# TensorE sums the preceding chunk while a chunk is copied, and the tail edges move to the middle of a graph kernel

## The chip, the cores and the metric

The kernel runs on one core of one Trainium2 chip. The metric is the device time of one execution in microseconds (us). Below, a chunk is 512 edges, and "the last chunk" is chunk 414, the 415th of 415.

## What is computed

There are N = 12,500 nodes with 64 features each and E = 212,500 edges, sorted by their destination. All is float32.

```python
h = relu(layernorm(x))                                # 12500 x 64
msg = relu(concat([h[src], edge_attr]) @ W_pre + b_pre)  # 212500 x 128
z_sum = segment_sum(msg, dst); deg = segment_sum(1, dst)
z = z_sum / max(deg, 1)
out = x + where(deg > 0, relu(z @ W_up + b_up) + h, h)
```

Each edge fetches the row h[src] of its source node: 212,500 rows of 256 bytes from arbitrary places. This is the gather.

## The kernel before, in words

The edges are cut into 415 chunks of 512, four tiles of 128, and a tail of 20 edges. `x` is normalized first and written to a table `h_table` in DRAM; the first ten chunks gather from `x` and are normalized on the fly.

For each chunk, GpSimd (POOL) issues four indirect DMAs (line 460), one for each tile, into one of ten buffers `comb`; SyncE (SP) loads the 64 edge features into the other half of the buffer. In three chunks of each twenty the last tile is fetched instead by 128 single-row DMAs that SP and ScalarE (ACT) issue. Then TensorE (PE) turns the four tiles (`turn`, line 623, into a PSUM bank), VectorE (DVE) copies them to SBUF (`evacuate`, line 873; ACT does it at line 548 for the first 15 chunks), TensorE multiplies by W_pre (`multiply`, line 629), VectorE makes the message (line 879: bias and relu in one maximum), TensorE sums the messages with a 0/1 matrix (`sum_window`, line 639), and VectorE adds the result to a window of 64 nodes in the accumulator `acc` (`add_window`, lines 889 to 894: a reduction of the 0/1 matrix for the degrees, the add of the sums, the add of the degrees). The 0/1 matrix is `one_hot`, line 866.

The order on each engine is written out by hand; semaphores join the engines. A body of 20 chunks (`body`) runs once before a loop, nine times in a first loop and ten times in a second; between the two loops stand some checks of the destinations (lines 964 to 985). While TensorE turns chunk n, it multiplies n - 1 and sums n - 2. GpSimd may gather chunk n once chunk n - 10 has been turned.

Each ten chunks, 300 nodes are finished: VectorE copies their sums to `sums` (`stage`, line 915), TensorE multiplies these by W_up (`project`, lines 647 and 648), VectorE divides, applies the relu and adds x + h (`finish`, `project_done`, lines 900 to 908), and SP stores them. After the second loop come the chunks still in flight, the tail of 20 edges (gathered at line 488, turned at 703, copied by ScalarE at 582, multiplied at 706, made a message at 992, summed at 711, added at 1000 and 1001), and the last 500 nodes in two parts of 250: ScalarE stages them (line 553), TensorE projects them, VectorE finishes them, SP stores each (line 423).

## Time and profile before

| | |
|---|---|
| median of three runs | 2049.65 us (2048.5 to 2051.82) |
| the profiled execution's own time | 2046.8 us |
| its span, first to last instruction | 2045.0 us |
| mean granted TensorE clock | 0.771 |
| TensorE busy | 1404.3 us, 69% |
| VectorE busy | 1211.8 us, 59% |
| GpSimd busy | 1533.8 us, 75% |
| ScalarE busy | 57.6 us, 3% |

The profiled execution lies 1.8 us over its span and 2.85 us under the median. The granted clock is 1.00 when TensorE gets its full 2.4 GHz and 0.50 at 1.2 GHz. "Busy" leaves out the time between two instructions, which for GpSimd's indirect DMAs is filled with their issue. The rows below come from the views of the trace; times in them are us from the start of the span.

### The profile page before, as it was taken

The numbers are of one execution on the slowest core, as the hardware profiler recorded it, in microseconds if no ns is written. First come the engines' busy times: TensorE is split into PE (matmuls) and PEld (weight loads), VectorE is DVE, ScalarE is ACT, GpSimd is POOL, SyncE is SP. The second block draws the span as 40 slices with busy tenths as digits, with TensorE's granted clock in tenths as the row PEclk, the third lists the DMA queues.
The fourth block names the chain that finished last, engine by engine and source line by source line (L and its number), as shares of the span: only waits on it lengthen the run. The fifth ranks groups of instructions, "written<-read, shape, count | busy, mean of one in ns | idle before, by whom it ended". The sixth has DMA issues, their size and how long they took to land.

```text
span 2045.0 us, 46743 instructions
## 1 busy us (share of the span) xinstructions
PE 1404.3 (69%) x8994; PEld 1355.5 (66%) x8994; DVE 1211.8 (59%) x2991; ACT 57.6 (3%) x107; POOL 1533.8 (75%) x1612
## 2 busy tenths in 40 slices
PE   1876776776676677676657666667666676766666
PEld 0866676676676666676657666667666676766666
DVE  7855555655555555555656555565555655556565
ACT  6400000000000000000000000000000000000000
POOL 7777777777777777777777777777777777777774
PEclk9877777767768777777767787787777877677887
DMA  6423332333333333333323333332333323333321
GB/s 181 94 57 59 59 62 59 61 59 65 60 61 60 62 59 61 59 61 62 59 56 63 63 61 62 58 62 60 65 59 61 62 59 62 61 60 59 62 55 27
DMA packets 381003, 129.78 MB, mean 63 GB/s; under 512 B 353526, under 2 KB 353869, under 8 KB 380601
## 3 DMA queue, kind: packets, MB, share of 16 engines
q1 hardware_dynamic: 320692, 73.29, 17.0%
q0 software_dynamic: 51328, 52.63, 14.1%
q14 instruction: 305, 2.50, 0.4%
q10 hardware_dynamic: 8664, 1.13, 0.3%
q8 instruction: 14, 0.23, 0.0%
HBM read 120.45 MB, written 6.43 MB: 62 GB/s over the span
## 4 chain that ended last, share of the span: by engine, by line
POOL 67%; issue 22%; PE 3%; DMA 3%; DVE 2%; POOLq 1%; ACT 1%; DVEq 0%; SPq 0%; ACTq 0%
POOL comb L460 67%; DMA comb<-h_table,src_idx 3%; PE bank L623 1%; PE bank L629 1%; ACT nodes L525 1%; PE bank L639 1%; DVE stats L758 1%; POOLq L480 1%; POOLq L458 0%; DMA nodes<-in_x_dram 0%; PE bank L647 0%; PE bank L648 0%; DVE nodes L768 0%; DVE e_stats L758 0%; DVE acc L820 0%
## 5 line engine op out<-in xcount | busy, mean ns | idle before, releaser
L460 POOL DMA_INDIRECT comb<-h_table,src_idx x1543 | 1472.3, 954 | 470.9 <-issue 460.5
L623 PE MATMUL bank<-ident,comb 128*128 128x128 f32 x1660 | 343.4, 343 | 580.2 <-DMA comb<-h_table,src_idx 565.5
L623 PEld LDWEIGHTS bank<-ident,comb 128*128 128x128 f32 x1660 | 230.4, 175 | 624.5 <-issue 407.1
L629 PE MATMUL bank<-w_pre,comb_t 128*128 128x128 f32 x3320 | 616.5, 348 | 30.2 <-ACT comb_t L548 27.0
L629 PEld LDWEIGHTS bank<-w_pre,comb_t 128*128 128x128 f32 x3320 | 575.3, 260 | 33.1 <-issue 25.1
L639 PEld LDWEIGHTS bank<-onehot,msg 128*128 128x128 f32 x3320 | 553.7, 252 | 1.9 <-DVE msg L879 1.8
L639 PE MATMUL bank<-onehot,msg 128*128 128x64 f32 x3320 | 550.5, 325 | 1.4 <-DVE msg L879 1.4
L873 DVE COPY comb_t<-bank 128x512 f32<-128x512 f32 x400 | 275.9, 690 | 448.7 <-PE bank L623 435.6
L879 DVE TENSOR_TENSOR msg<-bank,b_neg 128x512 f32<-128x512 f32 x415 | 286.2, 690 | 209.9 <-PE bank L629 203.2
L889 DVE TENSOR_REDUCE deg_win<-onehot 128x64 f32<-128x256 f32 x415 | 244.0, 588 | 50.8 <-issue 10.2
L866 DVE TENSOR_TENSOR onehot<-iota,rel_cols 128x256 f32<-128x256 f32 x415 | 174.2, 420 | 54.4 <-issue 54.4
L892 DVE TENSOR_TENSOR acc<-acc,bank 128x64 f32 x415 | 89.1, 215 | 36.2 <-PE bank L639 35.2
L894 DVE TENSOR_TENSOR acc<-acc,deg_win 128x64 f32 x415 | 94.7, 228 | 4.7 <-issue 0.5
L582 ACT ACTIVATE comb_t<-bank 128x20 f32<-128x20 f32 x1 | 0.2, 188 | 1937.7 <-PE bank L703 1937.7
L647 PE MATMUL bank<-w_up,sums 128*75 128x65 f32 x324 | 51.3, 253 | 2.7 <-ACT sums L553 2.7
L648 PE MATMUL bank<-b_last,sums 128*75 128x65 f32 x324 | 50.8, 251 | 0.0
L460 POOL DMA_INDIRECT comb<-in_x_dram,first_idx x40 | 40.1, 1002 | 13.9 <-issue 11.9
L647 PEld LDWEIGHTS bank<-w_up,sums 128*75 128x75 f32 x324 | 40.6, 170 | 2.8 <-issue 2.8
L648 PEld LDWEIGHTS bank<-b_last,sums 128*75 128x75 f32 x324 | 40.3, 169 | 0.0
L460 POOL DMA_INDIRECT comb<-h_table,first_idx x20 | 19.6, 978 | 7.5 <-issue 4.9
L525 ACT ACTIVATE nodes<-nodes,shift,rstd 128x64 f32<-128x64 f32 x68 | 23.0, 425 | 3.3 <-DVE shift L788 3.3
L515 ACT ACTIVATE acc<-zeros 128x2257 f32<-128x2257 f32 (+4 forms) x10 | 23.0, 2311 | 0.0
(100 smaller groups left out, 174.3 us busy)
## 6 DMA issues: line engine op xcount, KB each, us to landing
comb<-h_table ACTq DMA_DIRECT2D x4332, 0.2 KB
comb<-in_edge_attr_dram SPq DMA_DIRECT2D x415, 128.0 KB
comb<-h_table SPq DMA_DIRECT2D x2964, 0.2 KB
comb<-h_table,src_idx POOLq DMA_INDIRECT x1543
x_part<-in_x_dram SPq DMA_DIRECT2D x40, 75.0 KB
h_part<-h_table SPq DMA_DIRECT2D x40, 75.0 KB
out_dram<-res SPq DMA_DIRECT2D x40, 75.0 KB
nodes<-in_x_dram SPq DMA_DIRECT2D x3, 768.0 KB, 10.1
```

Source lines behind the costliest of these rows:

```text
L460: pool.indirect_dma_start(out=comb[k][:, j, 0:D], out_offset=None, in_=table[:, :], in_offset=bass.IndirectOffsetOnAxis(ap=index[:, j:j + ...
L623: last = pe.transpose(ps_t[k % 2][:, j * P:(j + 1) * P], comb[k][:, j, :], ident[:, :])
L629: last = pe.matmul(ps_m[k % 2][:, j * F:(j + 1) * F], comb_t[k % 2][:, j, :], w_pre[:, :], start=True, stop=True)
L639: last = pe.matmul(ps_w[k % 2][:, 0:WIN], msg[k % 2][:, j, :], onehot[k % U][:, j, :], start=(j == 0), stop=(j == J - 1))
L647: pe.matmul(o, own[:, 0, q, :], w_up[:, :], start=True, stop=False)
L648: last = pe.matmul(o, own[:, 1, q, :], b_last[:, :], start=False, stop=True)
L866: dve.tensor_tensor(onehot[k % U][:, :, :], iota[:, 0:WIN].unsqueeze(1).broadcast_to([P, J, WIN]), rel.unsqueeze(2).broadcast_to([P, J, WI ...
L873: dve.tensor_copy(comb_t[k % 2][:, :, :], ps_t[k % 2][:, :].rearrange("p (j e) -> p j e", j=J)).then_inc(evacuated, 1)
L879: dve.tensor_tensor(msg[k % 2][:, :, :], ps_m[k % 2][:, :].rearrange("p (j f) -> p j f", j=J), b_neg[:, :].unsqueeze(1).broadcast_to([P, J ...
L889: dve.tensor_reduce(deg_win[:, :], onehot[k % U][:, :, :].rearrange("p j w -> p w j"), AX.X, ALU.add).then_inc(deg_summed, 1)
L892: dve.tensor_tensor(z, z, ps_w[k % 2][:, 0:WIN], ALU.add).then_inc(added, 1)
L894: dve.tensor_tensor(deg, deg, deg_win[:, :], ALU.add).then_inc(deg_added, 1)
```

## The change

The change has three parts.

1. **The order in the pipeline.** While chunk n is turned, nothing of n - 2 is left: TensorE turns n, sums n - 1, multiplies n; VectorE copies n, adds the window of n - 1, makes the message of n. Within each ten chunks (u % 10), `stage` moves from 7 to 6, the projection from 8 to 6 and `finish` from 9 to 8; `stage` and `finish` now stand ahead of the copy.
2. **The tail.** Its gather stands ahead of GpSimd's bodies, and its other steps between the two loops, with a copy on VectorE in place of ScalarE's, in buffers and a bank of their own.
3. **The last nodes.** They are finished as 400 (four groups of 100) and 100, and TensorE reads their sums straight from `acc`; ScalarE's staging goes. The 400 need all chunks but the last two, the 100 need all.

```diff
         MP, MORE, LAST = 100, (4, 1), 2
@@ TensorE @@
             for n in range(FIRST):
...
                 turn(n, n % RING, n // RING + 1)
-                if n == 1:
+                if n >= 1:
+                    sum_window(n - 1, n - 1)
+                else:
                     pe.wait_ge(rel_cols_done, 4)
                     pe.wait_ge(weights_in, 16 * 4)
-                if n >= 1:
-                    multiply(n - 1, n - 1)
-                if n >= 2:
-                    sum_window(n - 2, n - 2)
+                multiply(n, n)
...
                         turn(n, k % RING, uses)
-                    multiply(n - 1, k - 1)
-                    sum_window(n - 2, k - 2)
-                    if u % (2 * U) == U + 3:
+                    sum_window(n - 1, k - 1)
+                    multiply(n, k)
+                    if u % (2 * U) == U + 1:
                         pe.wait_ge(staged, SB // 2 * i + (u // (2 * U) + 1))
-                        project(FP, FS)
+                        project(groups_of_sums(sums, FP, FS), FP, FS)
...
             pe.wait_ge(flag_ready, 1)
+
+            pe.wait_ge(tail_in, 16 * 4)
+            pe.wait_ge(tail_h_in, 16)
+            pe.transpose(ps_tail_t, tail_comb[:, :], ident[0:TAIL, 0:TAIL]).then_inc(tail_turned, 1)
+            pe.wait_ge(tail_evacuated, 1)
+            pe.matmul(ps_tail_m, tail_comb_t[:, :], w_pre[:, :], start=True, stop=True).then_inc(tail_multiplied, 1)
+            pe.wait_ge(tail_msg_ready, 1)
+            pe.matmul(ps_tail_w, tail_msg[:, :], tail_onehot[:, :], start=True, stop=True).then_inc(tail_summed, 1)
+            pe.wait_ge(tail_added, 2)
             with pe.Fori(MIDDLE, BODIES) as i:
                 body(i)
 
-            pe.wait_ge(tail_in, 16 * 4)
-            multiply(CHUNKS - 1, CHUNKS - 1)
-            pe.wait_ge(tail_h_in, 16)
-            pe.transpose(ps_t[CHUNKS % 2][:, 0:TAIL], tail_comb[:, :], ident[0:TAIL, 0:TAIL]).then_inc(turned, 1)
-            sum_window(CHUNKS - 2, CHUNKS - 2)
-            pe.wait_ge(evacuated, DONE)
-            pe.matmul(ps_m[CHUNKS % 2][0:TAIL, 0:F], comb_t[CHUNKS % 2][:, 0, 0:TAIL], w_pre[:, :], start=True, stop=True
-                      ).then_inc(multiplied, 1)
+            pe.wait_ge(added, CHUNKS - LAST)
+            pe.wait_ge(deg_added, CHUNKS - LAST)
+            pe.wait_ge(upd_made, LOOP_FIN)
+            project(sums_of(MORE0[0], MP, MORE[0]), MP, MORE[0], more_ps[0])
             sum_window(CHUNKS - 1, CHUNKS - 1)
-            pe.wait_ge(msg_ready, DONE)
-            pe.wait_ge(added, CHUNKS - 1)
-            pe.matmul(ps_w[CHUNKS % 2][:, 0:WIN], msg[CHUNKS % 2][0:TAIL, 0, :], tail_onehot[:, :], start=True, stop=True
-                      ).then_inc(summed, 1)
-
-            pe.wait_ge(upd_made, LOOP_FIN)
-            for e in range(EXTRA):
-                pe.wait_ge(staged, LOOP_FIN + e + 1)
-                project(NP, 2, more_sums[e], more_ps[e])
+            pe.wait_ge(added, CHUNKS)
+            pe.wait_ge(deg_added, CHUNKS)
+            project(sums_of(MORE0[1], MP, MORE[1]), MP, MORE[1], more_ps[1])
@@ VectorE @@
                     one_hot(n, k)
+                    if u % (2 * U) == U + 3:
+                        finish(2 * i + u // (2 * U), u // (2 * U), i + 1)
+                    if u % (2 * U) == U + 1:
+                        stage(2 * i + u // (2 * U), n - 1)
                     evacuate(n, k)
-                    if u % (2 * U) == U + 2:
-                        stage(2 * i + u // (2 * U), n - 2)
-                    message(n - 1, k - 1)
-                    add_window(n - 2, k - 2)
-                    if u % (2 * U) == U + 4:
-                        finish(2 * i + u // (2 * U), u // (2 * U), i + 1)
+                    add_window(n - 1, k - 1)
+                    message(n, k)
```

The order of the instructions at the three places that matter follows. First TensorE at the end of the kernel before: from the last turn to the last projection (`comb` buffers, `bank` is PSUM, `msg` and `onehot` make a window's sum; a branch closes the loop).

```order
L623 MATMUL bank0<-ident,comb4 128x128 x4
L627 REGISTER_ALU
L629 MATMUL bank3<-w_pre,comb_t1 128x128 x4
L639 MATMUL bank4<-onehot2,msg0 128x64 x4
L697 REGISTER_ALU
L697 COMPARE_AND_BRANCH
L629 MATMUL bank2<-w_pre,comb_t0 128x128 x4
L703 MATMUL bank1<-ident,tail_comb 128x20
L639 MATMUL bank5<-onehot3,msg1 128x64 x4
L706 MATMUL bank3<-w_pre,comb_t1 20x128
L639 MATMUL bank4<-onehot4,msg0 128x64 x4
L711 MATMUL bank5<-tail_onehot,msg1 128x64
```

And the same place in the changed kernel (its line 615 turns, 621 multiplies, 631 sums, 638 and 639 project).

```order
L615 MATMUL bank0<-ident,comb4 128x128 x4
L631 MATMUL bank5<-onehot3,msg1 128x64 x4
L619 REGISTER_ALU
L621 MATMUL bank2<-w_pre,comb_t0 128x128 x4
L700 REGISTER_ALU
L700 COMPARE_AND_BRANCH
L638 MATMUL bank6<-w_up,acc 100x65
L639 MATMUL bank6<-b_last,acc 100x65
...
L631 MATMUL bank4<-onehot4,msg0 128x64 x4
L638 MATMUL bank1<-w_up,acc 100x65
```

Behind the last turn stood two products with W_pre, three sums and the tail's three operations, then eight projecting matmuls; now there stand one sum, one product, eight projecting matmuls, one sum and two projecting matmuls.

Next VectorE at the end of the changed kernel, from the copy of the last chunk on (868 copies, 884 to 889 add a window, 874 makes a message, 895 to 903 finish nodes).

```order
L868 COPY comb_t0<-bank0 128x512 [waits multiplied,turned]
L878 REGISTER_ALU
L878 TENSOR_LOAD base_ok
L878 ISA x2
L884 TENSOR_REDUCE deg_win<-onehot3 128x64 [waits onehot_ready,deg_added,added]
...
L874 TENSOR_TENSOR msg0<-bank2,b_neg 128x512 [waits multiplied]
...
L884 TENSOR_REDUCE deg_win<-onehot4 128x64 [waits onehot_ready,deg_added,added]
...
L895 TENSOR_SCALAR deg_max<-bank6 100x4 [waits projected,res_ready,more_xh_made]
...
L895 TENSOR_SCALAR deg_max<-bank1 100x1 [waits projected,more_ready]
```

The window of chunk 413 is now added between the copy and the message of chunk 414; the `finish` of the loop's last 300 nodes, which stood among these steps, is two chunks earlier.

Last GpSimd ahead of its first body in the changed kernel (its line 461 gathers, 476 gathers the tail).

```order
L461 DMA comb3<-h_table,first_idx 128x64 x4
L461 DMA comb4<-h_table,first_idx 128x64 x4
L476 DMA tail_comb<-h_table,tail_src 20x64
L461 DMA comb5<-h_table,src_idx0 128x64 x4
```

Before, that one DMA stood behind the last of all gathers; now each gather from chunk 15 on has it ahead of it.

## Rows read from the trace of the kernel before

**Rows 1.** The page: GpSimd's part of the engine line, and the chain of waits.

```profile
PE 1404.3 (69%) x8994; PEld 1355.5 (66%) x8994; DVE 1211.8 (59%) x2991; ACT 57.6 (3%) x107; POOL 1533.8 (75%) x1612
POOL 67%; issue 22%; PE 3%; DMA 3%; DVE 2%; POOLq 1%; ACT 1%; DVEq 0%; SPq 0%; ACTq 0%
```

**Rows 2.** Waits: who waited for whom, us in total, times, longest.

```profile
POOL comb L460 <- issue: 477.3, 1564, 0.3
POOL comb L460 <- PE bank L623: 11.3, 37, 0.3
...
PE bank L693 <- DVE outside L978: 8.8, 1, 8.8
```

**Rows 3.** Line 460 from 400 to 740 us: durations ns, first and last start.

```profile
L460 POOL DMA_INDIRECT comb<-h_table,src_idx x271: 940/944/1223, 400.0 to 739.7; - x136
```

**Rows 4.** Timeline of the head: start, duration, instruction [idle before it].

```profile
66.57 1.06 PE L623 MATMUL bank<-ident,comb 128*128 128x128 f32 x4
...
83.12 0.94 POOL L460 DMA_INDIRECT comb<-h_table,src_idx  x1 [0.30 <-issue]
```

**Rows 5.** Timeline of the end, 2018 to 2042 us.

```profile
2018.41 1.91 PE L629 MATMUL bank<-w_pre,comb_t 128*128 128x128 f32 x8
...
2024.65 0.22 PEld L647 LDWEIGHTS bank<-w_up,sums 128*75 128x75 f32 x2
...
2025.03 0.94 POOL L460 DMA_INDIRECT comb<-h_table,src_idx  x1 [0.30 <-issue]
...
2025.65 0.30 PE L648 MATMUL bank<-b_last,sums 128*75 128x65 f32 x2
...
2026.27 0.89 POOL L488 DMA_INDIRECT tail_comb<-h_table,tail_src  x1 [0.30 <-issue]
...
2027.61 0.63 PE L623 MATMUL bank<-ident,comb 128*128 128x128 f32 x4 [1.66 <-DMA comb<-h_table,src_idx]
2028.08 1.06 PE L629 MATMUL bank<-w_pre,comb_t 128*128 128x128 f32 x8
2028.28 0.69 DVE L873 COPY comb_t<-bank 128x512 f32<-128x512 f32 x1 [2.10 <-PE bank L623]
...
2028.97 1.00 PE L639 MATMUL bank<-onehot,msg 128*128 128x64 f32 x8
2029.17 0.69 DVE L879 TENSOR_TENSOR msg<-bank,b_neg 128x512 f32<-128x512 f32 x1 [0.20 <-PE bank L629]
...
2030.00 0.60 DVE L889 TENSOR_REDUCE deg_win<-onehot 128x64 f32<-128x256 f32 x1
...
2030.85 0.23 PE L703 MATMUL bank<-ident,tail_comb 20*128 20x20 f32 x1
...
2031.33 0.16 DVE L900 TENSOR_SCALAR deg_max<-bank 75x4 f32<-75x4 f32 x1
...
2032.19 0.42 DVE L908 TENSOR_TENSOR res<-upd,xh 75x256 f32<-75x256 f32 x1
...
2033.26 1.10 PE L639 MATMUL bank<-onehot,msg 128*128 128x64 f32 x8 [0.82 <-DVE msg L879]
...
2035.40 0.23 DVE L894 TENSOR_TENSOR acc<-acc,deg_win 128x64 f32 x1
...
2036.39 0.20 DVE L1001 TENSOR_TENSOR acc<-acc,tail_onehot 20x64 f32 x1
...
2039.50 0.16 DVE L900 TENSOR_SCALAR deg_max<-bank 125x2 f32<-125x2 f32 x1 [2.90 <-PE bank L648]
...
2041.87 0.29 DVE L908 TENSOR_TENSOR more_res<-upd,more_xh 125x128 f32<-125x128 f32 x1
```

**Rows 6.** Busy time by window: PE, PEld, DVE, ACT, POOL, granted clock, DMA share, GB/s.

```profile
2025.00:2030.00 5.00, 3.34 (x37) 3.23 (x36) 2.56 (x7) 0.00 (x0) 1.84 (x2) 1.00 0.09 14
2035.00:2040.00 5.00, 2.55 (x12) 2.58 (x13) 1.38 (x8) 1.13 (x2) 0.00 (x0) 0.52 0.01 3
...
2043.00:2043.50 0.50, 0.00 (x0) 0.00 (x0) 0.00 (x0) 0.00 (x0) 0.00 (x0) 0.50 0.37 83
```

## What the change was forecast to do

> **What bounds the kernel now.** I read the page first, then the waits, then the timelines of the end and the head. The page has the chain of waits on GpSimd for 67% and on "issue" for 22% [rows 1]. The waits say what this issue is: 1564 gaps of at most 0.3 us between indirect DMAs, 477.3 us in all; behind TensorE GpSimd waits 37 times for 0.3 us at most, which is the same gap, so it never really waits for a free buffer [rows 2]. From 400 to 740 us its 271 gathers start over 339.7 us, one each 1.258 us, with a median duration of 0.944 us and a longest of 1.223 [rows 3]. A body of 20 chunks has 77 of them (80 less three fetched row by row), so 96.9 us, or 4.84 us a chunk, and from the first to the last gather nothing but GpSimd sets the time. The reader should see that a shorter path from a landed chunk to its window is worth nothing for 414 chunks, and everything for the last.
>
> The end is then the second thing to read. The last gather of a chunk starts at 2025.03, the last turn at 2027.61, and the last result is made at 2041.87 + 0.29 = 2042.16 [rows 5]; the span ends at 2045.0. These 17.4 us behind the turn are the kernel's drain. TensorE's granted clock is 1.00 in 2025 to 2030 and 0.52 in 2035 to 2040 [rows 6].
>
> **The tail's gather on GpSimd.** It moves from behind the last gather (2026.27) to ahead of chunk 15. The number of DMAs stays. So the last gather of a chunk now starts where the tail's did: 2026.27 in place of 2025.03, and everything behind it is 1.24 us later [rows 5]. This is the one cost that nothing hides. Its inputs were loaded before the table was stored, so I give its wait nothing.
>
> **The pipeline's order in the loops.** Each chunk has the same blocks. At full clock a turn takes 0.63, a product 1.06, a sum 1.00; the copy of 0.69 starts 0.04 behind the turn and is over when the sum has been issued (0.89 us from product to sum) [rows 5]. The product thus waits 0.1 us at most. With 2.7 us of work in 4.84, this and the 0.69 us message that the next sum needs are covered by the wait for the next landing. `finish` and `stage`, now ahead of a copy, stand in the same idle time. Value: 0. If the cover went, the next item would be TensorE's own sum (a rival below).
>
> **The head.** Chunk 15's first gather (83.12) needs chunk 5 turned, which is over at 66.57 + 1.06 = 67.63: 15.5 us to spare [rows 4]. The new order can add to a head chunk at most the copy and the message, 1.4 us, because these now lie inside its iteration; over five chunks 7 us. Value 0, bounds 0 and 0.
>
> **The middle.** TensorE already stands 8.8 us there for the checks, without a trace in GpSimd's waits [rows 2]. The tail's turn, copy, product, message, sum and adds come on top: between their first and last instruction lay 5.7 us at the end (2030.85 to 2036.59) with two chunks' work among them [rows 5], so 2 to 5.7 us. GpSimd may run nine chunks ahead, 43 us. Value: 0, at most 14.5 us of those 43 used up.
>
> **The end, step by step, at full clock** (rows of [rows 5], moved by 1.24):
> - last turn at 2028.85; VectorE copies 2029.52 to 2030.21; TensorE sums chunk 413 meanwhile, until 2030.35;
> - the product of 414 from 2030.27 to 2031.33; VectorE reduces and adds the window of 413 (0.60 and twice 0.23, one starting a little before the other ends) until 2031.3;
> - the message, 0.69, until 2032.1. TensorE has been given eight projecting matmuls over 100 nodes first. Over 75 nodes they took 2024.65 to 2025.95, 1.3 us; a product's block with 128 columns takes 0.11 for each of its 8 passes against 0.0675 for each of 16 here, so 100 columns take about 0.088 (an estimate between the two), 1.4 us: from 2031.15 to 2032.55. They cost 0.45 us over the message;
> - the sum of 414, 1.10, until 2033.7, and two adds until 2034.15;
> - finishing the 400: 75 nodes in four groups took 2031.33 to 2032.61, 1.28 us, and more partitions do not lengthen it; until 2035.4. The last 100's projection (4 passes, 0.4 us) is hidden by that. Their finish has one group in place of two: 2039.50 to 2040.51 would be the old one's 1.0, I take 0.85: until 2036.25;
> - the last store. It took 2.84 us from the last add to the end of the span. In its window of 2043.0 to 2043.5 the DMA engines are 37% busy and move 83 GB/s [rows 6]: 64 KB take 0.77 us. For 25.6 KB at that rate it is 0.31, so 2.4 us: 2038.6.
>
> That is 6.4 us less than 2045.0. What went: two products and two sums fewer between turn and end, the tail, the staging by ScalarE, and half of the last finish.
>
> The Trainium skill, "DMA: Bandwidth & Descriptors", section "Why a DMA increments its semaphore by 16 and not by 1", says that such a DMA is spread over the largest number of engines up to 16 that divides both sides' slowest dimension: 5 for 125 partitions, 10 for 100. The 37% share in the window is 6 of 16 engines, which agrees roughly with 5. By that rule the last store's data would take about 0.2 us rather than 0.3, and the sum would be 6.5.
>
> **The same at half clock.** A product takes 1.91 in place of 1.06 [rows 5], so 0.85 more for each block on the path: the sum of 413, the product, the sum of 414 make 2.55; the turn 0.43 (1.06 against 0.63 [rows 4, 5]); the sixteen projecting passes double, 1.3 more. Together 4.3: the end is at 2042.9, 2.1 us before the profile's. But the profile had the full clock until 2035 [rows 6]. Kernel before at half clock would have five such blocks between its last turn and its last add, about 4 us more, 2049.0. So like against like the gain is 6.4 at one level and 6.1 at the other. For the handovers by semaphore that I have not priced I take off 0.4 and forecast -5.8 us.
>
> **From the profile to the median.** The profiled execution took 2046.8, so by the rows 2040.4 with the full clock. The median is 2.85 us longer; I put the gain on it: 2049.65 - 5.8 = 2043.9 us, 0.28% less.
>
> **Rivals.**
> - **The clock takes most of it.** The changed kernel has its last projection of the loop three chunks before the end in place of one, so TensorE comes to the last turn after lighter work and is at half clock there, where the kernel before came at full. Then 2.1 less 0.4: 2048.0, no change. For it: TensorE's idle gaps before a landing are up to 1.66 us here, and the clock fell to 0.52 behind the last sums, while VectorE and ScalarE had the tail's steps [rows 5, 6]. Against it: the phase differs from run to run, so a median sees both levels on both sides. The Trainium skill, "TensorE: Matmul & The Clock Gate", section "What's actually happening", has the throttled state as the default and activity as what releases it. The rows agree in direction, and by it a shorter drain has more of its work before the release.
> - **Slower: TensorE at 1.2 GHz becomes the bound.** At half clock a chunk takes up to 1.06 + 1.91 + 1.91 = 4.9 us, with projections 5.1, and with one chunk less in flight the wait for a message has no other block to cover it. That is 0.26 over GpSimd's 4.84. At full clock it is 2.8. It decides once s x 5.1 + (1 - s) x 2.8 = 4.84, so with 89% of the time at half clock, a mean granted clock under 0.56; the trace has 0.771. At half clock throughout: 0.26 x 400 = 104 us, 2148; in a partial form some 2055. Speaks for it: only that the depth is what hid it. Against: 43 us of gathers ahead absorb any short stretch.
> - **The gather's pace shifts.** One gather each 1.258 us is 0.014 more than the median's 0.944 and the 0.3 of issue [rows 2, 3]; over the 1543 gathers of the bodies (80 + 19 x 77) that is 22 us of gathers that took longer than usual, for a reason that no row names. A different timing of VectorE and SP could make it half as much again, +11: 2054.9; or half as much, 2032.9.
> - **The change does in the loop what it says and nothing follows**: this is part of the forecast, not against it.
>
> **How the numbers follow.** Forecast 64%, its own range 2041 to 2045.5. Clock 22%. TensorE as the bound 4%. Gather's pace 10%, split to both sides. The measurement can tell 0.2%, 4.1 us, so faster is under 2045.55 and slower above 2053.75. Faster: the forecast's 0.64 less 0.04 at its upper edge, and 0.05 of the pace: 0.65. Slower: 0.03 of TensorE, 0.04 of the pace: 0.07. The rest is the same: 0.28. The three runs before already lie 3.3 us apart. The range of 8 in 10 is 2040.5 to 2049.5: it takes in the full-clock sum and most of the clock's rival.
>
> **What would show it.** Gathers at 1.25 to 1.26 us a piece from 83 us on, the last one about 1.2 us later than before; GpSimd still without waits over 0.3 us; TensorE's stall in the middle 2 to 6 us longer; from last turn to last result 7.4 us at full clock or 11.7 at half, where it was 14.6; ScalarE with two instructions fewer behind the loop. Wrong would be a last turn later than 2030, a body longer than 97 us, GpSimd waiting for a turn, or a drain over 12 us.

## The result and the profile after

| | before | after |
|---|---|---|
| median | 2050.78 us (7 runs, 2048.5 to 2051.82) | 2043.32 us (7 runs, 2037.28 to 2046.22) |
| ratio after to before | | 0.9962, 95% interval 0.9952 to 0.9972 |
| profiled execution: own time, span | 2046.8, 2045.0 us | 2042.93, 2041.1 us |
| mean granted clock | 0.771 | 0.743 |

The kernel is faster by 0.38%, some 7.5 to 8 us; 5.8 were forecast. The profile of before stands 4 us under its median, the profile of after 0.4 under its own, so the two profiles differ by only 3.9 us.

The page of after, as [rows 1] for before:

```profile
PE 1518.4 (74%) x8998; PEld 1410.6 (69%) x8998; DVE 1216.9 (60%) x2993; ACT 57.3 (3%) x104; POOL 1531.7 (75%) x1612
...
POOL 61%; issue 21%; PE 8%; DMA 6%; DVE 2%; ACT 1%; POOLq 1%; DVEq 0%; SPq 0%
```

GpSimd still carries the chain. TensorE is busy for 114 us more with four matmuls more, at a lower clock. The waits, beside [rows 2] (who waited for whom, total us, times, longest):

```profile
POOL comb L461 <- issue: 473.6, 1552, 0.3
...
DVE msg L874 <- PE bank L621: 306.9, 375, 7.1
DVE acc L887 <- PE bank L631: 59.7, 177, 2.9
...
POOL comb L461 <- PE bank L615: 14.9, 49, 0.3
...
PE bank L687 <- DVE outside L972: 6.7, 1, 6.7
```

VectorE waits for the product before a message 375 times, 306.9 us in all (302 times and 203.2 us before), and GpSimd, which sets the time, still never waits over 0.3 us for a turn. In the middle the checks' stall is 6.7 us, and the tail follows:

```profile
1068.96 0.29 PE L694 MATMUL bank<-ident,tail_comb 20*128 20x20 f32 x1 [0.42 <-DVE n_outside L975]
...
1071.70 0.21 DVE L991 TENSOR_TENSOR acc<-acc,tail_onehot 20x64 f32 x1
...
1072.26 1.11 PE L615 MATMUL bank<-ident,comb 128*128 128x128 f32 x4 [0.94 <-DVE acc L991]
```

From the tail's turn to the next chunk's turn it is 3.3 us. Now the end (timeline: start, duration, instruction, idle before it):

```profile
2025.28 0.94 POOL L461 DMA_INDIRECT comb<-h_table,src_idx  x1 [0.30 <-issue]
...
2027.69 1.09 PE L615 MATMUL bank<-ident,comb 128*128 128x128 f32 x4 [0.80 <-DMA comb<-h_table,src_idx]
2028.36 1.83 PEld L631 LDWEIGHTS bank<-onehot,msg 128*128 128x128 f32 x8
...
2028.82 0.69 DVE L868 COPY comb_t<-bank 128x512 f32<-128x512 f32 x1 [0.87 <-PE bank L615]
...
2030.18 2.02 PE L621 MATMUL bank<-w_pre,comb_t 128*128 128x128 f32 x8
...
2032.23 0.69 DVE L874 TENSOR_TENSOR msg<-bank,b_neg 128x512 f32<-128x512 f32 x1 [1.34 <-PE bank L621]
...
2034.60 1.91 PE L631 MATMUL bank<-onehot,msg 128*128 128x64 f32 x8
2036.65 0.22 DVE L887 TENSOR_TENSOR acc<-acc,bank 128x64 f32 x1 [2.92 <-PE bank L631]
...
2038.91 0.23 DVE L903 TENSOR_TENSOR more_res<-upd,more_xh 100x64 f32<-100x64 f32 x1
```

The last turn starts at 2027.69 and the last result is there at 2039.14, a drain of 11.45 us; in [rows 5] it was 2027.61 to 2042.16, 14.55. The message is made at 2032.9, but TensorE holds the sum until 2034.5, while it projects the 400 nodes at half clock: what the prediction priced at 0.45 us over the message is 1.6 here. The clock by window (the last three numbers: granted clock, DMA share, GB/s), beside [rows 6]:

```profile
2025.00:2030.00 5.00, 4.20 (x20) 3.93 (x20) 2.77 (x7) 0.00 (x0) 0.94 (x1) 0.50 0.13 29
2030.00:2035.00 5.00, 5.00 (x28) 5.00 (x28) 1.88 (x5) 0.00 (x0) 0.00 (x0) 0.50 0.02 3
```

### The profile page after: what moved, and what is told of

It is laid out like the page before. It is cut to its first block, busy times and chain, and to the rows that moved or that the text cites. A ratio compares the mean times of both kernels' runs of the same rounds, so it can differ in the third digit from the quotient of the medians.

```text
span 2041.1 us, 46748 instructions
## 1 busy us (share of the span) xinstructions
PE 1518.4 (74%) x8998; PEld 1410.6 (69%) x8998; DVE 1216.9 (60%) x2993; ACT 57.3 (3%) x104; POOL 1531.7 (75%) x1612
## 3 DMA queue, kind: packets, MB, share of 16 engines
q0 software_dynamic: 51328, 52.63, 12.2%
## 4 chain that ended last, share of the span: by engine, by line
POOL 61%; issue 21%; PE 8%; DMA 6%; DVE 2%; ACT 1%; POOLq 1%; DVEq 0%; SPq 0%
POOL comb L461 61%; DMA comb<-h_table,src_idx 6%; PE bank L621 3%; PE bank L615 2%; PE bank L631 2%; ACT nodes L526 1%; DVE stats L751 1%; POOLq L487 0%; PE bank L638 0%; PE bank L639 0%; POOLq L459 0%; DMA nodes<-in_x_dram 0%; DVE comb_t L868 0%; DVE e_stats L751 0%; DVEq L878 0%
## 5 line engine op out<-in xcount | busy, mean ns | idle before, releaser
L621 PE MATMUL bank<-w_pre,comb_t 128*128 128x128 f32 x3320 | 655.0, 359 | 53.3 <-ACT comb_t L549 27.3
L615 PE MATMUL bank<-ident,comb 128*128 128x128 f32 x1660 | 355.3, 353 | 430.2 <-DMA comb<-h_table,src_idx 417.9
L631 PEld LDWEIGHTS bank<-onehot,msg 128*128 128x128 f32 x3320 | 562.4, 255 | 44.9 <-DVE msg L874 41.3
L631 PE MATMUL bank<-onehot,msg 128*128 128x64 f32 x3320 | 581.6, 336 | 13.8 <-DVE msg L874 13.3
L615 PEld LDWEIGHTS bank<-ident,comb 128*128 128x128 f32 x1660 | 245.9, 181 | 490.2 <-issue 386.3
L874 DVE TENSOR_TENSOR msg<-bank,b_neg 128x512 f32<-128x512 f32 x415 | 287.0, 692 | 316.4 <-PE bank L621 306.9
L638 PE MATMUL bank<-w_up,sums 128*75 128x65 f32 x320 | 57.4, 276 | 0.0
L639 PE MATMUL bank<-b_last,sums 128*75 128x65 f32 x320 | 56.5, 273 | 0.0
L638 PEld LDWEIGHTS bank<-w_up,sums 128*75 128x75 f32 x320 | 49.8, 197 | 0.0
L639 PEld LDWEIGHTS bank<-b_last,sums 128*75 128x75 f32 x320 | 45.6, 192 | 0.0
L910 DVE COPY sums<-acc 128x600 f32 (+1 forms) x40 | 19.9, 498 | 0.0
```

The source lines that it names most:

```text
L615: last = pe.transpose(ps_t[k % 2][:, j * P:(j + 1) * P], comb[k][:, j, :], ident[:, :])
L621: last = pe.matmul(ps_m[k % 2][:, j * F:(j + 1) * F], comb_t[k % 2][:, j, :], w_pre[:, :], start=True, stop=True)
L631: last = pe.matmul(ps_w[k % 2][:, 0:WIN], msg[k % 2][:, j, :], onehot[k % U][:, j, :], start=(j == 0), stop=(j == J - 1))
L638: pe.matmul(o, own[:, 0, q, :], w_up[:, :], start=True, stop=False)
L639: last = pe.matmul(o, own[:, 1, q, :], b_last[:, :], start=False, stop=True)
L874: dve.tensor_tensor(msg[k % 2][:, :, :], ps_m[k % 2][:, :].rearrange("p (j f) -> p j f", j=J), b_neg[:, :].unsqueeze(1).broadcast_to([P, J ...
```

## The experiments

Each ratio is to the kernel before on the same chip. All but two keep the whole computation; the two with half of the gathers leave part of it out. A profile is of one execution, a ratio is from all of them.

### One part of the change at a time

The new order alone, on the kernel before:

```diff
-                    multiply(n - 1, k - 1)
-                    sum_window(n - 2, k - 2)
-                    if u % (2 * U) == U + 3:
+                    sum_window(n - 1, k - 1)
+                    multiply(n, k)
+                    if u % (2 * U) == U + 1:
...
             pe.wait_ge(tail_in, 16 * 4)
-            multiply(CHUNKS - 1, CHUNKS - 1)
             pe.wait_ge(tail_h_in, 16)
...
-            sum_window(CHUNKS - 2, CHUNKS - 2)
```

> The kernel before with the new order of the pipeline alone: turn n, sum n - 1, multiply n; the tail and the last nodes stay at the end as they were. The theory of the prediction (nothing in the loops, only the end counts): between the last turn and the last add one product, one sum and the 1.7 us finish of 300 nodes go, about 3.3 us at either clock, so 2047.5 us, a ratio of 0.9984. The rival, that the order itself costs in the loops because TensorE has less in flight: the same or slower than before, and GpSimd's waits for a turn grow over 0.3 us.

Measured: 2044.47 us against 2048.77, ratio 0.9983 (0.9974 to 0.9992), 3.5 us less. That is the number forecast for it, but the profile shows another make-up of it. The drain did not get shorter against the first profile of before: 14.6 us (2025.65 to 2040.23), at half clock; there it was 14.55, at full clock until 2035. What was less is the time up to the last gather. More on this below.

The tail in the middle alone:

```diff
+            pool.wait_ge(tail_in, 16 * 4)
+            pool.indirect_dma_start(
+                out=tail_comb[:, 0:D], out_offset=None, in_=h_table[:, :],
...
             def gather_body(i, with_rows):
...
-            pool.wait_ge(tail_in, 16 * 4)
-            pool.indirect_dma_start(
-                out=tail_comb[:, 0:D], out_offset=None, in_=h_table[:, :],
```

> The kernel before with the tail in the middle alone, old order, last 500 nodes still staged as 250 and 250. The theory: the last gather of a chunk moves back by 1.24 us, the end loses the tail's message and two adds, 1.0 to 1.5 us; together 0 (between -0.3 and +0.3), 2050.7 us. TensorE's stall in the middle grows by 2 to 3 us and GpSimd does not wait for it. The rival, that the stall in the middle reaches GpSimd: slower by what the stall grows, 2 to 5 us.

Measured: 2048.47 us, ratio 1.000 (0.999 to 1.001). The two sides cancel, as expected: the first gather of the bodies is at 84.2 us in place of 83.1, and the drain is 13.5 us (2030.62 to 2044.16), at full clock until 2035, in place of 14.55. Line 696 is here the first product of the checks:

```profile
POOL comb L465 <- PE bank L626: 11.6, 38, 0.3
...
PE bank L696 <- DVE outside L980: 8.8, 1, 8.8
```

TensorE's wait for the checks is the 8.8 us of [rows 2] again, the tail's steps behind it take 3.3 us, and none of it reaches GpSimd.

The last nodes alone:

```diff
-            for e in range(EXTRA):
-                pe.wait_ge(staged, LOOP_FIN + e + 1)
-                project(NP, 2, more_sums[e], more_ps[e])
+            pe.wait_ge(added, DONE)
+            pe.wait_ge(deg_added, DONE)
+            project(sums_of(MORE0[1], MP, MORE[1]), MP, MORE[1], more_ps[1])
```

> The kernel before with the last nodes alone changed: 400 and 100, projected straight from the accumulator; old order, the tail at the end. The theory: ScalarE's staging (0.7 us), the first projection of 250 nodes behind the last add (2.1 us, now ahead of it) and a shorter store (0.4) go, TensorE's sum of the last chunk is held up by 0.6; about -3.2 us, 2047.6 us. With the other two parts this adds up to 6.5 to 7.5. The rival, that the store and not the chain before it ends the run: under 1 us.

Measured: 2044.27 us, ratio 0.9982 (0.9973 to 0.9992), 3.7 us less. The drain is 11.3 us (2030.85 to 2042.15), at full clock until the last 2 us, against 14.55, 3.3 less, and from the last result to the end of the span it takes 1.9 us in place of 2.8.

The changed kernel again, measured together with these three:

> The changed kernel once more. 2043.3 us, 7.5 less than before. Its second profile: from the start of the last turn to the last result 7.4 us if TensorE has the full clock there and 11.5 if it has half of it (11.45 in the first profile, at half); the last turn 1 to 2 us either side of 2028.

Measured: 2040.64 us, ratio 0.9966 (0.9953 to 0.9979). The three parts alone make 1.7, 0.0 and 1.8 thousandths less, together 3.5; all at once 3.4. So they add up, within the intervals of a thousandth, and nothing of them cancels. The drain of this profile is 8.95 us (2027.30 to 2036.25), 2.5 less than in the first profile of the same code, with the clock at the one level for a part and at the other for the rest (busy time of PE, PEld, DVE, ACT, POOL, then granted clock, DMA share, GB/s):

```profile
2027.00:2032.00 5.00, 4.70 (x30) 4.73 (x31) 2.59 (x6) 0.00 (x0) 0.00 (x0) 0.66 0.01 3
2032.00:2037.00 5.00, 2.16 (x21) 1.92 (x19) 2.57 (x11) 0.00 (x0) 0.00 (x0) 0.83 0.09 20
```

The same code thus ends at 0.50 in one execution and at 0.66 and 0.83 in another, and 2.5 us hang on that.

### All profiles side by side: the stream and the drain

The new order alone gained 3.5 us though its drain was no shorter. So I read the stream of the 1543 body gathers and the drain in every profile (five of the last six rows belong to kernels that are described further down). "Drain" is from the last turn's start to the end of the last result.

| profile | order | first gather | last gather | stream | drain | clock in it |
|---|---|---|---|---|---|---|
| before | old | 83.1 | 2025.0 | 1941.9 | 14.55 | full, then 0.52 |
| tail only | old | 84.2 | 2028.1 | 1943.9 | 13.5 | full, then 0.66 and half |
| nodes only | old | 83.1 | 2028.4 | 1945.3 | 11.3 | full, half from 2040 on |
| order only | new | 82.7 | 2023.0 | 1940.3 | 14.6 | half |
| after | new | 84.7 | 2025.3 | 1940.5 | 11.45 | half |
| after again | new | 84.6 | 2024.8 | 1940.3 | 8.95 | 0.66, 0.83 |
| after, third time | new | 83.8 | 2024.8 | 1941.1 | 8.95 | 0.66, 0.83 |
| last nodes by 125 | new | 83.7 | 2025.2 | 1941.5 | 9.7 | 0.50, 0.84 |
| unread products | new | 83.3 | 2024.7 | 1941.4 | 8.4 | 1.00, 0.86 |
| three more edits | new | 82.0 | 2021.3 | 1939.3 | 11.8 | half |
| the same with unread products | new | 82.1 | 2023.3 | 1941.2 | 9.2 | full |
| two more edits and unread products | new | 82.0 | 2020.0 | 1938.0 | 8.4 | full |

Old order: 1941.9 to 1945.3, mean 1943.7. New order: 1938.0 to 1941.5, mean 1940.4. The two groups don't overlap, and 3.3 us lie between their means, though the three profiles of the old order differ by as much among themselves. It is not in the gaps: by the waits, those of before come to 477.3 + 11.3 = 488.6 us [rows 2], those of after to 473.6 + 14.9 = 488.5. It is in the durations. Here is the kernel before with the last nodes alone, that is with the old order (shortest, median and longest in ns, first and last start):

```profile
L456 POOL DMA_INDIRECT comb<-h_table,src_idx x1543: 940/944/1515, 83.1 to 2028.4; - x193
```

And the same line of the kernel with the new order alone:

```profile
L460 POOL DMA_INDIRECT comb<-h_table,src_idx x1543: 940/944/1240, 82.7 to 2023.0; - x193
```

The medians are equal and the longest differ. Over 1.31 us there are 3, 6 and 5 gathers in the profiles of the old order and none in the nine of the new. GpSimd's busy time says the same of all of them: 1533.8, 1535.7 and 1535.9 us in the old order, 1531.3 to 1532.2 in the six of the new that keep the same 1612 instructions. One such place in before (timeline: start, duration, instruction, idle before it):

```profile
1307.14 0.42 DVE L908 TENSOR_TENSOR res<-upd,xh 75x256 f32<-75x256 f32 x1
1307.20 1.51 POOL L460 DMA_INDIRECT comb<-h_table,src_idx  x1 [0.31 <-issue]
1307.48 0.41 DVE L866 TENSOR_TENSOR onehot<-iota,rel_cols 128x256 f32<-128x256 f32 x1
```

The slow gather begins 0.06 us behind the start of `finish`'s last instruction (`res`), and the one-hot of the next chunk follows at once. In the new order `finish` stands behind the one-hot, and the copy follows it. The same meeting in the kernel with the new order alone:

```profile
229.92 0.42 DVE L905 TENSOR_TENSOR res<-upd,xh 75x256 f32<-75x256 f32 x1
229.99 1.17 POOL L460 DMA_INDIRECT comb<-h_table,src_idx  x1 [0.30 <-issue]
230.26 0.68 DVE L870 COPY comb_t<-bank 128x512 f32<-128x512 f32 x1
```

The twelve profiles of the table make this a regularity. Twelve gathers of the old order begin 0.05 to 0.10 us behind the start of a `res`; each takes 1.48 to 1.53 us. Seventeen of the new order do; each takes 1.14 to 1.19. In the two places shown the gather ends 0.82 us behind the one-hot (1307.89) in the old order, and 0.82 us behind `res` (230.34) in the new. All 14 gathers over 1.31 us begin while VectorE runs `res`, and those that do cost 3.5 to 4.1 us over the usual 0.944 in a profile of the old order and 0.8 to 1.8 in one of the new, in the means 2.5 us of the 3.3.

It also tells what the long gathers of [rows 3] are. In before, 183 of the 1543 body gathers begin while VectorE runs a one-hot, a `res`, an `xh` or a `stage` (the first three read two tensors in SBUF, the last copies one from SBUF to SBUF). These take 15.4 us more than 0.944 each; the other 1360 together take 0.3 us more. In after it is 12.2 us for 171 and 2.1 for 1372. The 7540 gathers of the twelve profiles that begin while VectorE is idle take 0.944 us in the mean and at most 0.972.

A rival is the fetching of instructions: queue 14, which brings them, moves 305 packets in before and 265 in the kernels with the new order (page, part 3). But the slow gather at 239.34 in before, 1.52 us, has no packet of that queue from 8.9 us ahead of its start to 14.8 us behind it, and it too begins 0.06 us behind a `res`. No run moved these instructions of VectorE alone, so what in the chip joins the two engines is not shown.

### Where the cover of the loops is taken away

If each chunk has two gathers in place of four, GpSimd's pace (2.5 us a chunk, twice 1.258 [rows 3]) is no longer what the rest hides behind. Both kernels, the one before and the changed one, with the same edits (the changed one also has a wait of ScalarE for the flag of the checks):

```diff
-                        gather((U + u) % RING, h_table, src_idx[k][:, u % (2 * U), :],
-                               ROW_J if with_rows and u in ROW_U else J)
+                        gather((U + u) % RING, h_table, src_idx[k][:, u % (2 * U), :], 2)
...
-            with act.Fori(1, BODIES) as i:
-                for r in range(ROW_TILES):
-                    fetch_tile(i, r)
```

> The kernel before with half of the gathers in the bodies left out (tiles 2 and 3 of a chunk keep what an earlier chunk left, no single-row fetches), so that GpSimd needs 2.5 us a chunk and is no longer the bound. What bounds then is VectorE with 2.9 to 3.0 us a chunk; TensorE needs 2.2 at full clock and gets it. About 1250 us. It is the measure for the next.

> The changed kernel with the same gathers left out (and one wait of ScalarE for the flag added, which orders a later load). This takes away the cover of the loops. The theory of the prediction: a chunk's order now has copy, product and message in one row, so VectorE waits for the product in each chunk: 0.1 to 0.6 us a chunk slower than the one before, 40 to 240 us in all. The rival, that the new order is no worse in itself (the sum fills the copy): within 20 us of it.

Measured, one execution of each: 1242.41 us with the old order, 1457.76 with the new, 215 us more, or 0.54 us for each of the 400 chunks of the bodies. That lies in the 40 to 240 us that my theory gave and far from the "within 20" of its rival. The waits of the new order (who waited for whom, total us, times, longest), and a chunk of it:

```profile
POOL comb L462 <- PE bank L614: 266.2, 143, 12.4
...
PEld bank L630 <- DVE msg L875: 189.1, 336, 1.3
DVE msg L875 <- PE bank L620: 175.2, 397, 7.1
...
701.29 1.10 PE L630 MATMUL bank<-onehot,msg 128*128 128x64 f32 x8 [0.35 <-DVE msg L875]
...
702.23 1.15 PE L620 MATMUL bank<-w_pre,comb_t 128*128 128x128 f32 x8
...
703.42 0.69 DVE L875 TENSOR_TENSOR msg<-bank,b_neg 128x512 f32<-128x512 f32 x1 [0.38 <-PE bank L620]
...
704.16 0.55 PE L630 MATMUL bank<-onehot,msg 128*128 128x64 f32 x3 [0.35 <-DVE msg L875]
```

From sum to sum it is 2.87 us here, in a stretch with no `finish` and no `stage`; in such a stretch of the old order a chunk took 2.40 (copies at 700.62, 703.03, 705.43). Over a body of 20, with `finish`, `stage` and the index loads, it is about 67 us against 57, or 3.4 us a chunk against 2.8. VectorE waits for the product 397 times and TensorE for the message 336 times; with the old order the first of the two cost 17.1 us in 19 times and the second is not among the twelve largest. GpSimd waits for turns in both, 266.2 us with the new order and 110.8 with the old. So the shorter pipeline has a price, and under the full gathers it is hidden: 3.4 us are 70% of 4.84. Both ran at a granted clock of 0.94; what a chunk costs at half clock without its cover was not measured.

### The clock at the end

Unread products behind the blocks of the second half's loop, and nothing else:

```diff
-            def body(i):
+            def body(i, fill=False):
...
+                    if fill:
+                        for _ in range(4):
+                            pe.matmul(bank[7][:, 0:P], w_pre[:, :], ident[:, :], start=True, stop=True)
...
             with pe.Fori(MIDDLE, BODIES) as i:
-                body(i)
+                body(i, True)
```

> The changed kernel with four products more, that nothing reads, behind each chunk's product in the second half, 0.9 us at full clock and 1.8 at half; they keep TensorE from standing still before a landing. If the clock at the end costs what the prediction says: the granted clock of the second half rises from 0.74 to 0.9 or more, the drain behind the last turn is 7.4 us in nearly each run in place of up to 11.5, and the median falls by 2 to 3 us to 2041. If the clock follows something else it stays at 0.74, and TensorE, with 6.5 us of work a chunk at half clock, becomes the bound: 2100 us or more.

Measured: 2039.50 us, ratio 0.9964 (0.9951 to 0.9976), where 2041 us was expected; it was measured together with the kernel of the next section. The window of 1800 to 2000 us of this kernel (busy time of PE, PEld, DVE, ACT, POOL, clock, DMA share, GB/s):

```profile
1800.00:2000.00 200.00, 154.69 (x1211) 146.21 (x1210) 116.68 (x270) 0.00 (x0) 151.66 (x159) 0.94 0.28 60
```

The same window of after:

```profile
1800.00:2000.00 200.00, 156.24 (x884) 145.32 (x882) 114.63 (x268) 0.00 (x0) 151.62 (x159) 0.70 0.28 60
```

TensorE makes 37% more matmuls in slightly less busy time, at 0.94 in place of 0.70, and GpSimd's gathers keep their pace (159 in both). The drain, at full clock until about its last 3 us (1.00 in 2026 to 2031, 0.86 in 2031 to 2036), begins and ends here:

```profile
2027.26 0.63 PE L615 MATMUL bank<-ident,comb 128*128 128x128 f32 x4 [1.78 <-DMA comb<-h_table,src_idx]
...
2030.45 0.28 PEld L638 LDWEIGHTS bank<-w_up,acc 128*100 128x100 f32 x2
...
2031.94 1.06 PE L631 MATMUL bank<-onehot,msg 128*128 128x64 f32 x8
...
2035.40 0.23 DVE L906 TENSOR_TENSOR more_res<-upd,more_xh 100x64 f32<-100x64 f32 x1
```

8.4 us, of which the last unread products take 0.89 (2029.56 to 2030.45) in front of the projections: 7.5 without them by this subtraction, where the prediction had 7.4. As a time of the whole kernel the gain over the changed one is not resolved: 0.9964 against 0.9960 to 0.9966. What the clock is worth at the end shows in the drains (11.45, 8.95, 8.95 without, 8.4 with). The kernel of the next section, which has no unread products and ends with 375 and 125 nodes, takes 2.8 us more.

### The partitions of the last store

The last nodes as 375 and 125 in place of 400 and 100:

```diff
-    MP, MORE, LAST = 100, (4, 1), 2
+    MP, MORE, LAST = 125, (3, 1), 2
```

> The changed kernel with the last nodes as 375 (three groups of 125) and 125. The prediction put the last store's gain on its size; the Trainium skill's rule on how many DMA engines a store is spread over would give 5 for 125 partitions and 10 for 100, so here 25 rows on each of 5 engines, 0.45 us, against 10 rows on each of 10, 0.2. Theory: the rest is equal (12 large matmuls of 125 columns for 16 of 100), within 0.5 us of the changed kernel, 2043.5; in the trace the last store's packets run over 0.45 us and the DMA engines are some 31% busy in it.

Measured: 2042.27 us, ratio 0.9973 (0.9963 to 0.9983). From the last result to the end of the span it is 2.3 us, where the eight profiles with a last store of 100 partitions have 1.9. A window of a quarter of a microsecond in its last store (last three numbers: clock, DMA share, GB/s):

```profile
2038.50:2038.75 0.25, 0.00 (x0) 0.00 (x0) 0.00 (x0) 0.00 (x0) 0.00 (x0) 0.50 0.39 88
```

Two such windows in the last store of after:

```profile
2039.25:2039.50 0.25, 0.00 (x0) 0.00 (x0) 0.00 (x0) 0.00 (x0) 0.00 (x0) 0.50 0.58 118
2039.50:2039.75 0.25, 0.00 (x0) 0.00 (x0) 0.00 (x0) 0.00 (x0) 0.00 (x0) 0.50 0.72 161
```

In these windows a store of 125 partitions keeps 0.39 of the 16 engines busy, that is 6, and one of 100 partitions 0.58 to 0.72, that is 9 to 11. The Trainium skill, "DMA: Bandwidth & Descriptors", section "Why a DMA increments its semaphore by 16 and not by 1", gives the rule by which it is 5 engines for the one and 10 for the other. The trace agrees roughly, with 6 and 9 to 11. The store of 125 also has a quarter more bytes. From the store of before, with 125 partitions and twice the bytes (2.5 to 2.8 us in the profiles that have it), I estimate 0.1 us for them, so that some 0.3 of the 0.4 us are left for the partitions; it is one profile against eight.

### Three more edits, and two of them with the unread products

Three more edits on the changed kernel: ScalarE fetches the tail's 20 rows one by one on its own queue, so that GpSimd has no gather for it; the indices of the last head chunks are loaded ahead of the table's stores; and the 400 nodes are finished before VectorE reduces the last window.

```diff
-            pool.wait_ge(tail_in, 16 * 4)
-            pool.indirect_dma_start(
-                out=tail_comb[:, 0:D], out_offset=None, in_=h_table[:, :],
...
+                for p, off in zip(range(first, first + 10), offs):
+                    act.dma_start(tail_comb[p:p + 1, 0:D].bitcast(mybir.dt.uint8),
...
+            load_first_idx(2)
             for g, (first, past) in enumerate(PIECES):
...
-            add_window(CHUNKS - 1, CHUNKS - 1)
             dve.wait_ge(more_xh_made, 2)
...
                 if e:
+                    add_window(CHUNKS - 1, CHUNKS - 1)
                     dve.wait_ge(more_ready, e)
```

> The changed kernel with three more pieces taken out of what the profiles show on the path: the tail's 20 source rows are fetched one by one by ScalarE's queue, so GpSimd has one indirect DMA less (1.24 us); VectorE finishes the 400 nodes ahead of the last window's adds, while TensorE still sums (0.3 to 0.5 us); the sources of chunks 10 to 14 are loaded ahead of the stores of the table (GpSimd stood 2.8 us for them, the stores may end nearly as late: 0 to 1 us). If the time is the gather's stream plus the drain, all three count: 1.6 to 2.7 us less than the changed kernel in the same call, and the drain from last turn to last result is 7.9 at full and 11.0 at half clock. If something else bounds, nothing is seen.

> The one before with the unread products in the second half as well, which kept the full clock to the end in one profile. If that holds, the drain is 8.0 us (0.9 of it the last unread products) where it would be 7 to 11: on average 1 to 2 us less than the one before. If the unread products also cost something in the loops, no less.

> The changed kernel as it is, as the measure for the other two in this call: 0.9964 of the kernel before. A third profile of its end: drain 8 to 11.5 us.

Measured together: 2039.97 us, ratio 0.9956 (0.9944 to 0.9968); with the unread products 2038.66, 0.9950 (0.9937 to 0.9964); the changed kernel 2040.59, 0.9960 (0.9948 to 0.9972). The three edits brought 0.6 us where I expected 1.6 to 2.7, and the intervals overlap. The head did what it should. The first gather from the finished table, with the edits:

```profile
56.79 0.94 POOL L463 DMA_INDIRECT comb<-h_table,first_idx  x1 [1.96 <-DMA h_table<-nodes]
```

The same one in after:

```profile
57.84 0.94 POOL L461 DMA_INDIRECT comb<-h_table,first_idx  x1 [2.83 <-DMA first_idx<-in_src_dram]
```

It waits for the table's store now and no longer for its indices, and the bodies begin at 82.0 in place of 83.8. The miss is in the drain: 11.8 us at half clock and 9.2 at full, where 11.0 and 8.0 were expected. VectorE at the end of the kernel with the unread products:

```profile
2031.67 0.42 DVE L912 TENSOR_TENSOR more_res<-upd,more_xh 100x256 f32<-100x256 f32 x1
2032.43 0.58 DVE L893 TENSOR_REDUCE deg_win<-onehot 128x64 f32<-128x256 f32 x1 [0.33 <-issue]
...
2033.15 0.23 DVE L898 TENSOR_TENSOR acc<-acc,deg_win 128x64 f32 x1
2034.17 0.16 DVE L904 TENSOR_SCALAR deg_max<-bank 100x1 f32<-100x1 f32 x1 [0.79 <-PE bank L643]
```

Finishing the 400 first was a mistake of mine. The reduction of the last window needs only the one-hot and had run while TensorE projected (2030.79 in the kernel with unread products alone); now it and the 0.33 us for its address stand on the path, and so does the projection behind them. So the third edit is taken back, and the other two stay with the unread products:

> The changed kernel with what helped so far: the tail's 20 rows fetched by ScalarE's queue, the sources of chunks 10 to 14 loaded ahead of the table's stores, the unread products in the second half; VectorE's order at the end as in the changed kernel, because in the two runs before the finish of the 400 ahead of the last window pushed the window's reduction (0.6 us) and its load of an address (0.3) behind it. Then the drain is 8.4 us at full clock (9.2 with the other order), the last gather starts at the same place as in those two, and the median is 0.5 to 1 us less than theirs: 0.9945 of the kernel before. If the gather's own pace decides, which differs by some us from run to run, no difference to them is seen.

Measured: 2037.04 us against 2048.68, ratio 0.9938 (0.9925 to 0.9952), 12.7 us less than the kernel before, where 0.9945 was expected. The drain is 8.4 us again; its end:

```profile
2022.62 0.63 PE L619 MATMUL bank<-ident,comb 128*128 128x128 f32 x4 [1.33 <-DMA comb<-h_table,src_idx]
...
2026.14 0.59 DVE L893 TENSOR_REDUCE deg_win<-onehot 128x64 f32<-128x256 f32 x1 [0.22 <-issue]
...
2030.76 0.22 DVE L912 TENSOR_TENSOR more_res<-upd,more_xh 100x64 f32<-100x64 f32 x1
```

It is the fastest version that ran. Its interval overlaps that of the changed kernel only from 0.9948 to 0.9952, and the two were not measured together, so I call it probably, not surely, faster than the changed one; against the kernel before it is clear. The last gather was expected where it was in the two before it (2021.3 and 2023.3) and starts at 2020.0, at the end of the shortest stream of the table, so a part of the 12.7 us may lie in how the gathers fell and not in the edits.

## Why the prediction was right or wrong, point by point

The forecast was 2043.9 us, 2043.32 was measured; the sign, the range (2040.5 to 2049.5) and the likeliest case held. The number came out so close because misses of both signs met in it.

**Right.**
- The tail's gather, 1.24 us ahead of the stream: with the tail alone the first body gather starts at 84.2 in place of 83.1, and nothing is gained.
- The loops' own work and the head: 0 was forecast for both, and GpSimd has no wait over 0.3 us for a turn.
- The middle: 2 to 5.7 us more for TensorE, hidden. It is 3.3 us, with the wait for the checks 6.7 in place of 8.8.
- The drain: 7.4 us at full clock and 11.7 at half were forecast. Measured are 8.4 less the 0.89 of unread products, so 7.5, and 11.45.

**Missed: "The pipeline's order in the loops. Value: 0."** For what I priced there, the chunk's own work, this holds: without cover the new order costs 0.54 us a chunk, and under the full gathers none of it is seen. But the stream of gathers is 3.3 us shorter in the mean with the new order (nine profiles against three). The step that failed is the one by which `finish` and `stage` "stand in the same idle time" and cost nothing: it asked only whether GpSimd would wait for VectorE's results, and not whether VectorE's instructions make a gather itself longer. By the twelve profiles they do, and with `finish` behind the one-hot the longest of these meetings are gone, 2.5 of the 3.3 us. I had named 22 us of gathers that took longer than usual "for a reason that no row names", and put their shift among the rivals with 10%, half of it to either side. A small piece of that rival, on its fast side, came. The sum of 22 was also too high, for it took the gaps as 0.300 us where they are 0.305: 8 us are gaps, and 12 to 19 us, by profile, are long gathers.

**Missed: like against like in the clock.** I wrote that "a median sees both levels on both sides" and took the gain as nearly the same at either. In the profiles it was not so. The three of the old order came to the last turn at full clock, and of the six of the new order without unread products three had half clock throughout and the other three changed between the levels. So the clock's rival came in part: with drains of 11.45, 8.95 and 8.95 us, mean 9.8, against 7.5 at full, it took 2.3 us of the 7.1 that the drain could have given. Three profiles against six show a tendency at the end; over the whole kernel it is clear, for the mean granted clock was 0.769 to 0.795 in every execution with the old order and the full gathers, and 0.731 to 0.760 in every one with the new order, the full gathers and no unread products.

**Mis-sized: the last store.** I took it from 2.84 to 2.4 us, by bytes alone. It is 1.9, with some 10 engines in place of 6 and 40% of the bytes. The sentence with the Trainium skill's rule had pointed that way, and still gave only 0.1 us for it. The step "they cost 0.45 us over the message" was given for full clock alone; at half clock the projections held the last sum up by 1.6.

**The sum.** In place of -5.8: the last turn, 1.24 us for the tail less 3.3 of the stream, is 2.1 us earlier; the drain is 4.8 shorter (14.55 to 9.8); the store 0.9. Together -7.8, against medians 7.5 apart and a ratio that stands for 7.8. The parts come from one profile of before and a few of the others, so the agreement to some tenths is luck.

**The rivals.** TensorE as the bound did not come: the mean granted clock is 0.743, and I had put the point of decision at 0.56. The kernels with two gathers a chunk show the price of the shorter pipeline (the new order is 17% slower there), but at a granted clock of 0.94; no run brought TensorE to half clock throughout.

## What to carry to other kernels

Where one engine's stream sets the time, only the work behind its last item counts, and pipeline depth can be given away for a shorter drain as long as a chunk's work (3.4 us here without the cover) stays well under the stream's pace (4.84); test that by thinning the stream, not by looking at the whole time. Price a drain at both clock levels, and ask in which the change will arrive, since here that was worth 1.5 to 4 us (8.95 and 11.45 against 7.5), as much as one of the edits. Sort the long instructions of the engine that sets the time by what the other engines run as they begin: they may not wait for a neighbour and still be lengthened by it. Where an engine has idle time ahead of a wait, do there what needs only old inputs, such as the last window's reduction: moved behind the wait, it landed on the path.

## What the runs showed of the hardware

- Unread products between the blocks raised the granted clock from 0.70 to 0.94 in 1800 to 2000 us, and the gathers kept their pace: 151.66 us of busy time against 151.62.
- A store's time went by the number of partitions as well as by its bytes: 1.9 us to the end with 100 partitions, 2.3 with 125 and a quarter more bytes, 2.5 to 2.8 for 125 partitions and two and a half times the bytes.
- An indirect DMA on GpSimd that waits for nothing takes 0.944 us if VectorE is idle as it begins (7540 of them, at most 0.972), and up to 1.53 us if VectorE has just begun one instruction that reads two tensors in SBUF and another such follows at once. Which it meets depends on the order of instructions on VectorE.
